# Index copies for the next chunk, issued among the gathers of the present chunk

**Profiler page.** The page is one execution under the profiler, slowest core; times in us unless marked ns, Lnnn a source line. Parts: engine busy times, 40 slices in busy tenths (PEclk is TensorE's granted clock), DMA queues, the critical chain, the costliest instruction groups (busy, mean ns, idle before and its releaser), DMA issues.

```text
span 2163.8 us, 23385 instructions
## 1 busy us (share of the span) xinstructions
PE 1580.5 (73%) x6037; PEld 1023.2 (47%) x6037; DVE 934.9 (43%) x2539; ACT 824.8 (38%) x1119; POOL 1429.5 (66%) x1746
## 2 busy tenths in 40 slices
PE   2002686668888788797887797878878889698776
PEld 1002676644555444454554454445535455355446
DVE  6755356534344234352342442433433334343336
ACT  3757333343344233342442342424424244244213
POOL 6764667656666766766666676676666666676660
PEclk9999956789899889899798898888989799798788
DMA  5111344322222222222222222222222222222223
GB/s 97 26 22 49 95 102 113 103 65 47 64 48 58 54 48 48 44 68 44 58 59 44 48 68 44 48 59 54 48 58 49 52 60 53 39 68 45 48 63 73
DMA packets 83186, 126.12 MB, mean 58 GB/s; under 512 B 29494, under 2 KB 31269, under 8 KB 82821
## 3 DMA queue, kind: packets, MB, share of 16 engines
q0 software_dynamic: 45056, 48.85, 14.4%
q1 hardware_dynamic: 36371, 74.90, 11.2%
q10 hardware_dynamic: 1650, 1.04, 0.3%
HBM read 121.29 MB, written 3.40 MB: 58 GB/s over the span
## 4 chain that ended last, share of the span: by engine, by line
PE 26%; issue 24%; another core or an unknown queue 18%; POOL 13%; DVE 10%; ACT 5%; DVEq 2%; DMA 1%; POOLq 1%; ACTq 0%
PE psum L1279 12%; POOL ring L565 12%; PE psum L1260 9%; ACT ring L607 4%; DVE ring L1075 2%; DVE sums L1064 2%; PE psum L1311 1%; DVE early L987 1%; DVE attr L952 1%; DMA ring<-node_table,idx 1%; PE psum L1227 1%; POOL idx L560 1%; DVE early L991 1%; PE psum L1340 1%
## 5 line engine op out<-in xcount | busy, mean ns | idle before, releaser
L565 POOL DMA_INDIRECT ring<-node_table,idx x1280 | 1236.6, 966 | 603.0 <-issue 529.8
L1279 PE MATMUL psum<-table_sb,early_x 128*128 128x455 f32 x2240 | 974.2, 583 | 37.7 <-issue 31.5
L1279 PEld LDWEIGHTS psum<-table_sb,early_x 128*128 128x128 f32 x2240 | 445.0, 205 | 487.1 <-issue 481.2
L1260 PE MATMUL psum<-ring 128*128 128x120 f32 x2560 | 433.2, 321 | 254.7 <-issue 122.7
L1260 PEld LDWEIGHTS psum<-ring 128*128 128x128 f32 x2560 | 388.4, 228 | 337.3 <-issue 235.2
L987 DVE TENSOR_TENSOR early<-psum,digit_hot 128x455 f32<-128x455 f32 x160 | 100.9, 631 | 873.9 <-remote 689.6
L687 ACT ACTIVATE early_x<-early,minus_ids 128x256 f32<-128x256 f16 x560 | 369.5, 742 | 136.6 <-remote 103.4
L654 ACT ACTIVATE ring<-attr 128x512 f32<-128x512 f32 x160 | 100.2, 627 | 576.3 <-DVE attr L952 416.0
L678 ACT ACTIVATE early<-early 128x256 f32<-128x256 f32 x40 | 16.7, 417 | 403.8 <-DVE early L1008 309.8
L526 POOL DMA_INDIRECT early_x<-in_x,early_idx x128 | 122.2, 954 | 67.0 <-issue 47.5
L1260 PE MATMUL psum<-early 128*128 128x120 f32 x576 | 107.2, 342 | 80.8 <-issue 48.5
(11 more groups left out here) (156 smaller groups left out, 671.5 us busy)
## 6 DMA issues: line engine op xcount, KB each, us to landing
attr<-in_edge_attr SPq DMA_DIRECT2D x79, 512.0 KB
ring<-node_table,idx POOLq DMA_INDIRECT x1280
early<-in_edge_attr SPq DMA_DIRECT2D x36, 256.0 KB
src_all<-in_src SPq DMA_DIRECT2D x16, 512.0 KB
early<-key_rows SPq DMA_DIRECT2D x10, 512.0 KB
early_x<-degree_rows SPq DMA_DIRECT2D x2, 1568.0 KB
early_x<-in_x,early_idx POOLq DMA_INDIRECT x128
node_table<-table_sb SPq DMA_DIRECT2D x1, 1666.0 KB, 6.1
```

Source lines behind the costliest of these rows:

```text
L565: nc.gpsimd.indirect_dma_start(out=feat[:, u, j, D:BLOCK], out_offset=None, in_=table, in_offset=bass.IndirectOffsetOnAxis(ap=idx[:, u, j: ...
L1260: last = nc.tensor.matmul(to[:, 0:3 * WINDOW], features[:, j, 0:2 * D], hots[:, j].rearrange("p k n -> p (k n)"), start=(j == 0), stop=(j ...
L1279: last = nc.tensor.matmul(pick_ps[k % 2].rearrange("p (b c) -> p b c", b=SPLIT), node_hot[:, k, a], table_sb[:, a * SPLIT:(a + 1) * SPLIT, ...
```

**Timings so far.**

- time, median of 3 runs: 2152.24 us (2150.59 to 2157.14)
- profiled execution, its own time: 2165.65 us
- its span in the profile: 2163.8 us
- GpSimd busy: 1429.5 us (66%)
- gathers, L565: 1280 times, 1236.6 us busy, 603.0 us idle ahead of them
- TensorE matmuls busy: 1580.5 us (73%), at a mean granted clock of 0.874
- VectorE, ScalarE busy: 934.9 us, 824.8 us
- chain that ended last: TensorE 26%, issue 24%, another core or an unknown queue 18%, GpSimd 13%, VectorE 10%

**Computes.**

```python
seg = lambda v: jax.ops.segment_sum(v, dst, num_segments=n)
xs = x[src]
deg_w = jnp.maximum(seg(edge_weights), 1.0)
deg_c = jnp.maximum(seg(jnp.ones_like(edge_weights)), 1.0)
norm = edge_weights / jnp.sqrt(deg_w[src] * deg_w[dst])
gcn = seg(norm[:, None] * xs) @ Wgcn + bgcn
sage = x @ Wsage_s + seg(xs) / deg_c[:, None] @ Wsage_n + bsage
agg_w = seg(edge_weights[:, None] * xs)
gin = ((1.0 + gin_eps) * x + agg_w) @ Wgin + bgin
gconv = x @ Wgc1 + agg_w @ Wgc2 + bgc
eop = seg(edge_weights[:, None] * jax.nn.relu(xs + edge_attr)) @ Wedge + bedge
mixed = jnp.einsum('k,knd->nd', weights, jnp.stack([gcn, sage, gin, gconv, eop]))
# result: layernorm(x + mixed)
```

**Change tried.** GpSimd copies the four columns of indices of the *next* chunk ahead of the first and of the fifth gather of the present one, into the next slot of `idx`. Whether the copies are done is asked once, where the chunk that uses them begins. The two copies of the first late chunk are issued ahead of the loop, and `e_src` gets one chunk more, which holds the first late chunk's indices again, for the copy that the last chunk of a pass makes. The wait for earlier gathers to be done with a slot of `idx` moves to the slot that is written next. `gathers_begun`, which nothing waits for, is counted once a chunk.

```diff
+RUN = 4
+RUNS = TILES // RUN
-        e_src = sb("e_src", [P, CHUNKS, TILES], U32)
+        e_src = sb("e_src", [P, CHUNKS + 1, TILES], U32)
...
             pool.wait_ge(flip_used, FLIPS - DST_FLIPS)
+            nc.gpsimd.tensor_copy(e_src[:, CHUNKS], e_src[:, BASE]).then_inc(src_wrapped, 1)
+            pool.wait_ge(src_wrapped, 1)
             pool.wait_ge(base_stored, 1)
             n_pass = pool.value_load(passes[0:1, 0:1], min_val=1, max_val=WINDOWS)
+
+            def stage(c, u, tiles):
+
+                nc.gpsimd.tensor_copy(idx[:, u, tiles], e_src[:, bass.ds(c + BASE, 1), tiles].rearrange("p c j -> p (c j)")).then_inc(staged, 1)
+
+            for k in range(RUNS):
+                stage(0, 0, slice(k * RUN, (k + 1) * RUN))
...
                 with pool.Fori(0, LATE_STEPS) as i:
                     for u in range(UNROLL):
                         it = v * LATE + i * UNROLL + u
-                        pool.wait_ge(gathered[u], (v * LATE_STEPS + i) * (16 * TILES))
+                        pool.wait_ge(staged, (it + 1) * RUNS)
+                        pool.wait_ge(chunk_product, it + 1)
+                        pool.sem_inc(gathers_begun, 1)
                         for j in range(TILES):
-                            if j % HALF == 0:
-                                tiles = slice(j, j + HALF)
-                                nc.gpsimd.tensor_copy(idx[:, u, tiles], e_src[:, bass.ds(i * UNROLL + u + BASE, 1), tiles].rearrange("p c j -> p (c j)")).then_inc(staged, 1)
-                                pool.wait_ge(staged, it * 2 + j // HALF + 1)
+                            if j % RUN == 0:
                                 if j == 0:
-                                    pool.wait_ge(chunk_product, it + 1)
-                                pool.sem_inc(gathers_begun, 1)
+                                    pool.wait_ge(gathered[(u + 1) % UNROLL], (v * LATE_STEPS + i + (u + 1) // UNROLL) * (16 * TILES))
+                                stage(i * UNROLL + u + 1, (u + 1) % UNROLL, slice(j, j + RUN))
                             nc.gpsimd.indirect_dma_start(
                                 out=feat[:, u, j, D:BLOCK], out_offset=None, in_=table,
                                 in_offset=bass.IndirectOffsetOnAxis(ap=idx[:, u, j:j + 1], axis=0),
```

More of the change, by code:

```diff
@@ L290, in build @@
         dst_flip_used = sem("dst_flip_used")
-        w_lifted = sem("w_lifted")
+        src_wrapped, w_lifted = sem("src_wrapped"), sem("w_lifted")
         cuts_set, sign_done, weight_done = sem("cuts_set"), sem("sign_done"), sem("weight_done")
```

**Estimate beforehand.** GpSimd's gathers were taken to set the pace only just, with TensorE close behind. Of 108 us of landing waits about 25 stay, leaving 83; 7 from the clock make 90, so 2152 to 2062 us, between 2015 and 2110.

**Effect.** The edit cost 3.1% of the run time.

| | before | after |
|---|---|---|
| time, median | 2157.1 us (2150.47 to 2161.58, 10 runs) | 2223.01 us (2214.25 to 2227.77, 10 runs) |
| span of the profiled execution | 2163.8 us | 2226.0 us |
| granted clock, whole span | 0.874 | 0.854 |

The kernel became slower: the ratio of after to before is 1.0306, with a 95% interval of 1.0284 to 1.0327.

What follows compares the result with a forecast made beforehand.

Steps and rivals of the forecast that it cites:

- A shorter pause between gathers: GpSimd, late chunks: gather to gather across a copy falls from 1.07 us to 0.20 + 0.30, saving 1.1 us a chunk.
- the 108 us that VectorE waits for landings: Turns: a faster GpSimd can give back these 108 us and hardly more; about 25 us stay, leaving 83 us.
- TensorE's 146 us of idle by issue: TensorE in the turns: this idle time, 146 us, was claimed to stay unchanged.
- A TensorE that stops less often: TensorE's clock: with fewer stops it may hold its upper clock a little longer, for some 7 us.
- the sum: Whole kernel: the predicted saving of 90 us, from 2152 to 2062 us.
- The way to the slower side that it named: TensorE waits as long by issue, and denser gathers lengthen these gaps by a tenth, 15 us: 2167 us; slower, chance 0.02.

**Why the prediction was wrong.**

The main cause: GpSimd's gathers, packed more closely, hold up TensorE, in the steps from one matmul to the next and in the signals that tell other engines of a result, by more than the saved waits for gathers are worth. A slow step is one of over 0.62 us from a matmul record to the next; what it has beyond 0.38 us is counted. Without those that are only a pick (a product that fetches rows from the table in SBUF) at TensorE's lower clock, and without those from one product to the next, TensorE lost 300 us within products in the five turns of 28 chunks with the change, and 134 us before. With the gathers of the last 156 late chunks left out the kernel took 1645.35 us and nothing was lost in this way. With nothing but the wait behind each copy put back into the changed kernel, it took 2173.74 us, 49 us less than the 2223.01 us of the change, and the loss within products fell to 143 us.

- **A shorter pause between gathers.** The prediction took 0.57 us a half chunk off GpSimd. It was 0.71 us in one half, where 1.07 us from gather to gather across a copy became 0.36, and 0.63 us in the other, where it had been 0.99. Four gathers and a copy go from 5.78 and 5.71 to 5.07 us wherever nothing holds them up. This step held, and was even too small.
- **What the chain can get back is the 108 us that VectorE waits for landings.** That held in full: in the trace of the change this wait has no row left, where 25 us were expected to remain. The chunks' products, which wait for it, take 84 us less.
- **TensorE's 146 us of idle by issue stay as they are.** This is the step that failed. The prediction took TensorE's pace as its own property. It depends on GpSimd: ahead of the chunks' products idle by issue went from 146 to 130 us, but ahead of the picks, which the prediction left out, from 32 to 136, in sum from 178 to 266 us. All time lost in slow steps went from 223 to 379 us, 156 us more against the 108 us saved, and the part within products by 166.
- **A TensorE that stops less often holds its upper clock longer, for 7 us.** The other way round. It doesn't stop less often: the granted clock in the turns fell from 0.88 to 0.85, and the mean pick matmul went from 583 to 598 ns. Without the gathers the clock was 1.00 throughout the turns.
- **Nothing ahead of the turns was in the sum.** There 27.5 us were lost. While the first 32 gathers ran in 40.2 us instead of 46.2, ScalarE stood 9 to 12 us from one copy out of PSUM to the next, because TensorE's signals that its results were there came up to 29.0 us behind the end of the matmul (2.8 us at most before), and TensorE in its turn stood behind ScalarE.
- **The way to the slower side that it named** was the right mechanism, longer gaps by issue under denser gathers, sized at a tenth (15 us, 2167 us in all) where the gaps rose by half and more, and given a chance of 0.02. The trace of before showed these gaps, 146 us of TensorE's idle time without a releaser, but nothing of what they hang on; they were a reason for a wider range.

What rules out the nearest rivals: that GpSimd's sequencer no longer stands still is not it, since a wait that leaves the pause at 0.36 us gave 2221.95 us, and fourteen short memsets ahead of each copy without any wait, with the pause near 1 us, gave 2194.99 us and turns as long as before. That TensorE merely has fewer breaks is not it either: with the gathers left out it had none and ran at a granted clock of 1.00, and with the wait put back VectorE waited only 39.6 us for landings and TensorE's slow steps still fell by 138 us. Nor are the added slow steps picks at the lower clock: those hold 66 us before and 67 with the change. Full DMA engines aren't it: in a slow stretch of the changed kernel, 865 to 882 us, they were busy for 18% and moved 28 GB/s. Nor is one long break needed: with eight memsets at each gather, which spread the gathers evenly, 0.46 to 0.60 us apart, nothing was lost within products, and the time of 2226.09 us came from gathers that were now late (995 us of waiting for them).

So the time has two sides. Closer gathers cost TensorE its pace, wider ones make the chunks late (as the spacing widens, the loss within products falls from 300 us to none, while the waits for gathers rise from none to 1127 us), and of all these runs the kernel before stands lowest, between the two: 2157 us with 46.2 us for 32 gathers, against 2223 us with 40.2, and, with twenty-five memsets ahead of each copy, 2317 us with 50.7.

What stays open: by which path gathers reach TensorE. The signals came late before the change as well, and for VectorE more often (102 of 160 picks left it idle for over 1 us past their end, 64 with the change), so late signals by themselves don't account for the growth of the slow steps. The Trainium skill, in "Runtime: NRT & Kernel Launch", section on instruction fetch mechanics, says that each engine's sequencer fetches its instructions ahead in blocks of 16 KiB through a DMA queue of its own. The pages of the profiles agree for one of their two instruction queues, number 8, which moved 53 packets, 0.87 MB, in the kernels before, after and without gathers alike, with 0.2% of the DMA engines' time; the packets of the other, number 14, have 8 KB. But of the 34 runs of five or more slow steps in the changed kernel, 24 have no packet of either queue from 2 us ahead of the run to its end, so these are not such transfers. The run that leaves the gathers out takes away descriptors and data at once, and doesn't tell these apart. That the wait put back still leaves 17 us to the kernel before was not followed up; its slow steps are 18 us above those of before, 9 of them within products.

**What to carry to other kernels.**

An engine that is off the path, or on it only in part, can still slow the others by how closely it issues its work: before taking a pause out of a stream of indirect DMAs, look at the other engines' idle time by issue, and take it as something that may grow. When a saved wait doesn't show, compare the engines group by group, busy and idle together; groups that don't use what was made faster, here the picks, show the price. Before steps are counted as held up, take out those that the lower clock explains. A filler of the same length is a cheap test of whether a wait is worth its pause or its order.

**What was not expected of the hardware.**

TensorE's slow steps within chunk products mostly lie on a grid of 0.70 us (starts at 1133.67, 1135.07, 1135.80, 1136.50 and 1137.91 us), in the middle of products that wait for nothing. While gathers run closely, a semaphore that TensorE raises can come 29.0 us behind the end of its matmul; with the gathers left out, VectorE took every pick within 0.4 us. A gather starts 0.30 us after a gather, but 0.16 us after a copy. Memsets of one column on GpSimd follow one another after some 0.03 us, though each is busy for 0.11 us, so seven cover only 0.28 us.
